# Latent attention: both value products of an item behind the first pair's scores

## The edit

For each item n >= 2, both value products of item n - 2 are issued behind the scores of the first pair of item n, and none behind those of the second pair. The matmuls, their operands, the banks and the waits inside each function stay.

```diff
@@ -1397,8 +1397,9 @@
                         end = min(issued + 2, CHUNKS)
                         item_scores(n, pair, issued, end)
                         issued = end
-                        if n >= 2:
-                            item_products(n - 2, pair)
+                        if n >= 2 and pair == 0:
+                            item_products(n - 2, 0)
+                            item_products(n - 2, 1)
                 for n in range(ITEMS - 2, ITEMS):
                     for kb in range(2):
                         item_products(n, kb)
```

## The computation

```python
# b = 4, t = 1024, 16 heads of 16, all float32
latent = layernorm(x @ Wdkv.T, ln_g, ln_b)
q, k = apply_rope(q), apply_rope(k)
scores = jnp.einsum('bhqd,bhkd->bhqk', q, k) / np.sqrt(HEAD_DIM)
scores = jnp.where(causal, scores, -jnp.inf)
attn = jax.nn.softmax(scores, axis=-1)
out = jnp.einsum('bhqk,bhkd->bhqd', attn, v)
```

## Where the time went without the edit

| of the profiled execution | |
|---|---|
| its own time | 2438.27 us |
| span | 2436.2 us |
| TensorE matmul busy | 2298.1 us (94%) |
| TensorE weight load busy | 1535.6 us (63%) |
| VectorE busy | 1529.9 us (63%) |
| ScalarE busy | 920.4 us (38%) |
| L1344, scores of the items | 2560 records, 386.7 us busy |
| L1374, value products | 2560 records, 188.4 us busy |
| L881, exponentials | 640, 320.1 us busy, 552 ns each |

### Its profile

How to read it: one execution, slowest core, us unless ns; L and a number is a source line. 1 busy time by engine, 2 the same in 40 slices (tenths; PEclk the granted TensorE clock), 3 DMA queues, 4 the chain that set the end, 5 groups by cost and what they waited for, 6 DMA issues and landing times.

```text
span 2436.2 us, 42306 instructions
## 1 busy us (share of the span) xinstructions
PE 2298.1 (94%) x15332; PEld 1535.6 (63%) x15333; DVE 1529.9 (63%) x4508; ACT 920.4 (38%) x1960; POOL 308.6 (13%) x418
## 2 busy tenths in 40 slices
PE   6999989999999989999999999999999899969997
PEld 3555665665656565665557666665557656659997
DVE  4676467856665678846664778656674678544443
ACT  3443234653442325544431335634431246512221
POOL 2000110210110111201100111211001101131111
PEclk9999999998999999999999999999999999979999
DMA  4766200003675000005665000016762000141111
GB/s 130 150 133 115 47 1 1 2 16 81 141 158 110 18 1 1 2 15 129 147 133 97 2 1 2 2 39 147 158 123 38 1 1 2 79 152 53 58 52 35
DMA packets 245152, 156.79 MB, mean 64 GB/s; under 512 B 23995, under 2 KB 236168, under 8 KB 244584
## 3 DMA queue, kind: packets, MB, share of 16 engines
q1 hardware_dynamic: 186968, 116.16, 21.5%
q10 hardware_dynamic: 53248, 25.18, 4.9%
q0 software_dynamic: 4752, 13.02, 1.6%
HBM read 39.29 MB, written 14.32 MB: 22 GB/s over the span
## 4 chain that ended last, share of the span: by engine, by line
PE 61%; SPq 15%; DVE 10%; DMA 6%; ACT 3%; issue 2%; POOL 2%; ACTq 0%; DVEq 0%; POOLq 0%
SPq L494 15%; PE ps L1344 12%; PE ps L1374 7%; DMA arena<-arena 6%; PE ps L1440 5%; PE ps L1454 5%; PE ps L1121 4%; PE ps L1309 4%; DVE arena L1623 4%; PE ps L1040 3%; PE ps L1059 2%; PE ps L995 2%; PE ps L930 2%; PE ps L1013 2%; PE ps L1024 1%
## 5 line engine op out<-in xcount | busy, mean ns | idle before, releaser
L881 ACT ACTIVATE arena<-ps 128x512 f32<-128x512 f32 (+1 forms) x640 | 320.1, 552 | 274.2 <-PE ps L1344 271.5
L1344 PE MATMUL ps<-arena 32*128 32x256 f32 (+1 forms) x2560 | 386.7, 379 | 0.0
L1344 PEld LDWEIGHTS ps<-arena 32*128 32x128 f32 x2560 | 272.7, 184 | 111.8 <-issue 72.9
L1309 PE MATMUL ps<-arena 32*128 32x512 f32 (+3 forms) x1536 | 333.2, 525 | 3.9 <-ACT arena L871 3.9
L1040 PE MATMUL ps<-arena 128*128 128x512 f32 (+3 forms) x768 | 288.0, 495 | 13.1 <-ACT arena L787 10.0
L787 ACT ACTIVATE arena<-ps,neg_max 128x128 f32<-128x128 f32 (+7 forms) x256 | 189.8, 741 | 274.6 <-DVE neg_max L1608 249.6
L1059 PE MATMUL ps<-arena 128*128 128x512 f32 (+3 forms) x768 | 261.4, 487 | 11.2 <-issue 7.0
L1623 DVE STREAM_TRANSPOSE arena<-arena 128x512 f32<-128x512 f32 (+3 forms) x384 | 190.9, 549 | 108.6 <-DMA arena<-arena 107.5
L1013 PE MATMUL ps<-turned_t,arena 128*128 128x512 f32 x512 | 240.9, 597 | 1.1 <-ACT turned_t L752 1.1
L1059 PEld LDWEIGHTS ps<-arena 128*128 128x128 f32 x768 | 144.0, 190 | 141.2 <-issue 117.4
L1040 PEld LDWEIGHTS ps<-arena 128*128 128x128 f32 x768 | 135.3, 192 | 148.3 <-issue 120.0
(11 more groups left out here) (218 smaller groups left out, 3215.1 us busy)
## 6 DMA issues: line engine op xcount, KB each, us to landing
arena<-arena SPq DMA_DIRECT2D x384, 128.0 KB
arena<-arena SPq DMA_DIRECT2D x384, 64.0 KB
arena<-arena ACTq DMA_DIRECT2D x128, 128.0 KB
arena<-in_w_qkv SPq DMA_DIRECT2D x32, 384.0 KB, 3.9
arena<-arena ACTq DMA_DIRECT2D x128, 64.0 KB
arena<-in_w SPq DMA_DIRECT2D x2, 4096.0 KB, 16.9
xres_ids<-sorted_res SPq DMA_DIRECT2D x35, 129.0 KB, 2.3
xin<-sorted_rows SPq DMA_DIRECT2D x35, 128.0 KB, 2.1
```

What stands on the lines that cost most here:

```text
L881: nc.scalar.activation(mprobs_t[n % BUFS][:, j, 0:QUARTER + more], ps[:, item_bank(n, j), 0:QUARTER + more], ACT.Exp).then_inc(mexp_done, 1)
L1309: last = nc.tensor.matmul(ps[:, MAX_BANK[m], at:at + n], q_heads_t[rows_j, g, t * P:(t + 1) * P], k_heads_t[rows_j, g, c * BANK:c * BANK + ...
L1344: return nc.tensor.matmul(ps[:, item_bank(n, j), kb * QUARTER:kb * QUARTER + n_q], k_heads_t[rows_j, g, keys_at:keys_at + P], q_heads_t[ro ...
```

## Timing with the edit

Change in run time: +2.5%.

The changed kernel took 2508.01 us (median of six runs, 2495.16 to 2511.59), the kernel before 2440.96 us (median of six, 2434.31 to 2446.68). The ratio is 1.0248, with a 95% interval of 1.0227 to 1.027. The profiled execution of the changed kernel has a span of 2493.1 us, against 2436.2 us.

What follows compares the result with a forecast made beforehand. The prediction took TensorE to lead the chain in the latent score and value loop, with a bare wait for a PSUM bank after the change. A loss of 0.4 us over 160 items gives 64 us: 2500 us, range 2470 to 2530 us.

Steps and rivals of the forecast that it cites:

- The bare wait: Latent loop: second pair's scores 1.1 us, then about 0.75 us waiting for the exponential, then up to 1.06 us.
- Two products in a row: Latent loop, TensorE: an item's two value products issued together cost 0.57 us and about 0.43 us, 1.0 us.
- The length of an item: Latent loop: an item of full width takes 3.8 to 3.9 us after the change, against 3.4 us before.
- The loss an item: Latent loop: the mean item loses 0.4 us, as chunks run ahead and diagonal items are narrower; 160 items give 64 us.
- The total: Whole kernel: 2500 us, 2470 to 2530 us for 8 in 10; slower 0.85.
- The way to the other side: Latent loop: halved layout switches save, exponential frees its bank early; an item wins 0.25 us, kernel near 2400 us; faster 0.10.

## Looking back

### Why the prediction was right

**The main cause.** Two pairs of scores now stand directly behind one another, and the second needs a PSUM bank that the first one's exponential must have read. The gaps of more than 0.41 us in which the weight loads of the scores waited for an exponential add up to 93.8 us in the changed kernel and 2.5 us in the kernel before; the latent loops grew by 52.1 us in all, as the new order also saves. A group of four extra matmuls that takes 0.57 us, put into the gap 23 times a batch, left the loop at 150.1 us; put behind the value products instead, the groups made it 160.0 us. In four items that have no maximum chunks beside them the new order cost 0.38 us an item with three score banks and won 0.52 us an item with four. That with chunks beside them the whole loss is this wait, too, rests on the extra matmuls and on the gaps, since four score banks leave the chunks too few.

**The bare wait.** The forecast had 1.1 us for the second pair's scores, then about 0.75 us until the held loads go on, then up to 1.06 us. In the item read from the changed kernel it is 1.92 us from the first load of the second pair's scores until the held loads go on (1058.47 to 1060.39), where the forecast had 1.85 us, and 1.05 us after it. In 0.74 us of the 1.92 us no load was issued; without chunks it was 1.08 us. This step held.

**Two products in a row, 1.0 us.** Measured 1.00 us. A group in a row with others costs 0.43 us and one between scores 0.57 us; in the run with the extra groups behind the products, 23 of them cost 9.9 us, 0.43 us each. The Trainium skill, "TensorEngine Tiling (Array Packing)", section "Key Properties", says that changing the tiling mode drains TensorE; the 0.14 us that a group in a row saves agree with that, though no run here splits them further.

**The length of an item.** Forecast 3.8 to 3.9 us for full width; the item read took 3.97 us with chunks, and one without chunks 3.87 us (products at 1068.81 and next at 1072.68). In the kernel before the same two items took 3.54 us and 3.44 us, so each lost 0.43 us. The forecast's 3.4 us for the old length has no row beside it, but it is near.

**The loss an item, 0.4 us, 64 us in all: the term that was mis-sized.** The loops grew by 52.1 us over 160 items, 0.33 us each. By the forecast a full item loses 0.4 to 0.5 us, and 0.4 us was taken for the mean, since chunks run ahead and some items are narrower. That allowance was too small. In the second batch, 22 of the 37 stretches from the products of one item to those of the next grew by 0.43 us, with and without chunks alike, so the chunks gave nothing back; the 15 in which the products end a unit, and are narrower, grew by only 0.22 us. The forecast also read the length of the loop before from a view whose window began at 925 us and so missed the first 6 of 160 exponentials: the loop was 137.2 us, 3.43 us an item, not 132.5 us. Nor does its 3.35 us follow from that view: 154 exponentials are 38.5 items, which gives 3.44 us. The loss was added up from the stretches of one item, so these slips did not enter the total.

**The total.** Forecast 2500 us, 2470 to 2530; measured 2508.01 us, 67 us above the kernel before. The two profiled executions (2495.16 us and 2438.27 us) differ by 56.9 us. The loops give 52.1 us of it; 5.3 us more lie ahead of the first loop, where nothing was changed and the mean granted clock was 0.99 against 1.00. The other 10 us between the medians go with the granted clock as well. The six executions of the changed kernel took 2495.16 us at a mean clock of 0.984, 2500.03 us at 0.982, and 2507.49 to 2511.59 us at 0.976 to 0.978. The kernel before, in 13 other executions, took from 2438.11 us at 0.986 to 2457.68 us at 0.977. So that the 64 us of the forecast and the 67 us between the medians lie so near is in part luck: the waits cost 52 us, and the forecast had no term for the clock.

**The way to the other side.** It was that halving the switches between scores and products saves 0.14 us for the products and as much for the scores, and that the exponential frees its bank early enough, so that an item wins 0.25 us. A saving exists: with four score banks the new order won 0.52 us an item where no chunks ran. But most of it is not from switches: once no bank was missing, the scores of two pairs took 1.06 us together, as long as those of one pair alone. The condition was not met: with three banks the held loads go on only 0.65 us after ScalarE begins, and little can be issued until then (0.74 to 1.08 us pass without a load). Exponentials cut from 0.59 us to 0.22 us won 12.4 us a batch in the new order and 7.1 us in the old one. The old order was held by the same dependence in part: with four score banks its items without chunks took 0.18 us less each (12.88 us for four instead of 13.59 us).

### What to carry to other kernels

When results rotate through few buffers, other work between two producers is not only work: it covers the time until the consumer frees the next buffer (0.65 us here, covered by 0.57 us of products before the change). Before work of one kind is put together to save switches, write down for each buffer which consumer must be done and what runs meanwhile. Extra work put in the suspected gap, and the same work beside it, tells idle time from busy time in two runs. A list of waits also holds pauses that are no waits, so look at the length of the single ones (0.41 us against 0.52 to 1.08 us here). And a buffer taken from a neighbour to cure a wait can return as the neighbour's wait (115.2 us here).

### What the runs showed that I had not expected

Where nothing was changed, stretches between the loops differ by up to 9.4 us within one execution, and the granted clock goes with it. The stretch from one latent loop to the next in the changed kernel (start and end, length, then busy us and records of PE, PEld, DVE, ACT and POOL, the granted clock, and at the end the DMA's share and GB/s):

```profile
543.20:932.20 389.00, 367.02 (x1805) 237.78 (x1798) 249.80 (x712) 132.62 (x274) 40.11 (x50) 1.00 0.39 82
1082.30:1480.70 398.40, 377.04 (x1805) 242.53 (x1798) 249.63 (x712) 132.66 (x273) 39.98 (x50) 0.97 0.37 80
```

The record counts of TensorE are equal, the busy time of VectorE and ScalarE is the same within 0.2 us, and the stretch at a mean clock of 0.97 is longer. With the extra matmuls behind the products, one of four loops took 167.3 us instead of 160.0 us; near its end the clock was 0.50, the lower of its two levels (1.2 GHz). TensorE was busy for all but 0.05 us of the 40 us up to 1620, and for 9.1 us of the 10 us from 1640 on, in which the clock fell:

```profile
1580.00:1620.00 40.00, 39.95 (x460) 24.41 (x456) 27.75 (x92) 20.39 (x43) 12.36 (x22) 1.00 0.01 2
...
1640.00:1650.00 10.00, 9.10 (x100) 5.25 (x94) 3.78 (x9) 4.46 (x9) 1.21 (x1) 0.93 0.01 2
1650.00:1660.00 10.00, 8.64 (x53) 4.40 (x48) 0.00 (x0) 3.64 (x7) 0.00 (x0) 0.50 0.01 2
```

The other three loops ran the same work at a clock of 1.00. What made the clock fall there and not in them stays open.
